# A token-mixing and FP4 feed-forward layer on 8 cores: third token tile folded onto both partition halves, k and v mixed by scaled weights

**Trace summary.** The page is one execution under the profiler, slowest core; times in us unless marked ns, Lnnn a source line. Parts: engine busy times, 40 slices in busy tenths (PEclk is TensorE's granted clock), DMA queues, the critical chain, the costliest instruction groups (busy, mean ns, idle before and its releaser), DMA issues.

```text
span 73.0 us, 1174 instructions; the slowest of 8 cores (71.9 to 73.3 us)
## 1 busy us (share of the span) xinstructions
PE 61.3 (84%) x332; PEld 48.6 (67%) x332; DVE 55.7 (76%) x170; ACT 44.3 (61%) x128; POOL 37.4 (51%) x70
## 2 busy tenths in 40 slices
PE   0991199999999689999979957997999999999920
PEld 0990177688569579998958836775786687575500
DVE  0076842669999997999899969999989999896020
ACT  3303995056689889899896754576657556442300
POOL 5100047024993999649908797830249878432000
PEclk9999999999999999999999999999999999999999
DMA  0999999999600000000000000000000000020201
GB/s 2 266 163 196 298 329 289 367 351 331 241 3 0 0 0 9 13 0 0 0 0 0 0 0 0 9 0 0 0 0 0 0 0 0 0 62 4 62 0 42
DMA packets 2406, 5.55 MB, mean 76 GB/s; under 512 B 440, under 2 KB 1120, under 8 KB 2272
## 3 DMA queue, kind: packets, MB, share of 16 engines
q1 hardware_dynamic: 2256, 5.47, 25.1%
q10 hardware_dynamic: 144, 0.01, 0.1%
HBM read 5.18 MB, written 0.30 MB: 75 GB/s over the span
## 4 chain that ended last, share of the span: by engine, by line
PE 51%; DVE 17%; DMA 10%; ACT 8%; POOL 4%; issue 4%; SPq 1%; DVEq 0%
PE bank L1138 14%; PE bank L1168 11%; DMA patch_t<-in_patches 10%; PE bank L1045 7%; PE bank L1084 4%; POOL ln L335 3%; PE bank L1074 3%; PE bank L1150 3%; DVE gu_nat L714 2%; DVE bank L695 2%; PE bank L1072 2%; PE bank L1076 1%; DVE q_abs L722 1%; ACT own_w L477 1%; ACT q_abs L517 1%
## 5 line engine op out<-in xcount | busy, mean ns | idle before, releaser
L1138 PE MATMUL bank<-gu_t,x_dqt 128*111 128x512 f32 (+3 forms) x54 | 12.6, 380 | 1.3 <-ACT x_dqt L533 1.1
L1045 PE MATMUL bank<-w_t,patch_t 128*111 128x256 f32 (+1 forms) x36 | 11.0, 468 | 3.1 <-DMA patch_t<-in_patches 3.1
L1138 PEld LDWEIGHTS bank<-gu_t,x_dqt 128*111 128x111 f32 (+1 forms) x54 | 8.4, 163 | 4.3 <-ACT x_dqt L533 1.5
L1045 PEld LDWEIGHTS bank<-w_t,patch_t 128*111 128x111 f32 (+1 forms) x36 | 7.3, 209 | 5.7 <-DMA patch_t<-in_patches 3.4
L329 POOL TENSOR_TENSOR gu_nat<-gu_nat,q_scale 128x768 f32<-128x768 f32 (+1 forms) x4 | 5.5, 1384 | 8.0 <-DVE gu_nat L323 7.9
L1168 PE MATMUL bank<-dn_t,h_dqt 128*111 128x256 f32 (+3 forms) x36 | 9.2, 386 | 0.0
L695 DVE TENSOR_REDUCE bank<-gu_nat 128x48 f32<-128x768 f32 (+1 forms) x4 | 3.6, 890 | 6.4 <-DMA gu_nat<-in_w_gate_up 6.4
L1030 PE MATMUL bank<-ident 128*128 128x128 f32 x30 | 5.7, 360 | 2.0 <-POOL cst L344 2.0
L1030 PEld LDWEIGHTS bank<-ident 128*128 128x128 f32 x30 | 5.2, 265 | 2.0 <-POOL cst L344 2.0
L1168 PEld LDWEIGHTS bank<-dn_t,h_dqt 128*111 128x111 f32 (+3 forms) x36 | 5.2, 164 | 2.0 <-issue 1.1
L517 ACT ACTIVATE q_abs<-gu_nat 128x768 bf16<-128x768 f32 (+1 forms) x4 | 3.2, 790 | 5.3 <-DVE gu_nat L714 5.3
(11 more groups left out here) (107 smaller groups left out, 155.7 us busy)
## 6 DMA issues: line engine op xcount, KB each, us to landing
gu_nat<-in_w_gate_up SPq DMA_DIRECT2D x3, 384.0 KB, 8.2
att_t<-in_w_mix SPq DMA_DIRECT2D x1, 1024.0 KB, 10.7
w_t<-in_w_embed SPq DMA_DIRECT2D x2, 384.0 KB, 6.6
dn_nat<-in_w_down SPq DMA_DIRECT2D x1, 704.0 KB, 11.6
patch_t<-in_patches SPq DMA_DIRECT2D x2, 333.0 KB, 7.7
gu_nat<-in_w_gate_up SPq DMA_DIRECT2D x1, 256.0 KB, 8.4
patch_t<-in_patches SPq DMA_DIRECT2D x1, 222.0 KB, 8.4
out<-res SPq DMA_DIRECT2D x2, 96.0 KB
```

What stands on the lines that cost most here:

```text
L1045: nc.tensor.matmul(ps[0:n, 0:C], patch_t[:, at:at + n], w_t[:, c, :], start=(c == 0), stop=False)
L1138: last = nc.tensor.matmul(ps[0:n, 0:2 * cn], x_dqt[a][:, j, k, 0:n], gu_t[w][:, k, 2 * c0:2 * (c0 + cn)], start=(k == a == w == 0), stop=( ...
```

**Old kernel.**

- median of 3 runs: 75.81 us (75.2 to 75.83)
- the profiled execution: 75.1 us, its span 73.3 us (core 0)
- spans of the 8 cores: 71.9 to 73.3 us
- busy in the span: PE 61.6 us (84%), VectorE 55.6 (76%), ScalarE 44.4 (61%), GpSimd 37.4 (51%)
- chain that ended last: PE 44%, VectorE 19%, DMA 12%, ScalarE 8%
- DMA: 5.56 MB, loads over by 21 us

**Task.**

```python
h = concat([cls_token, patches(x) @ W.T + b]) + pos_enc        # 37 tokens per image, 256 features
n = layernorm(h);  xt = layernorm(n, ln_w, ln_b);  x_prev = xt shifted by one token, 0 for the first
K = (xt*mk + x_prev*(1-mk)) @ Wk.T                             # V with mv, Wv; R = sigmoid(... mr, Wr)
S_t = S_{t-1} * decay + K_t;  rwkv = (S * exp(time_first) + K) * V
h = h + n + (R * rwkv) @ Wo.T
x = layernorm(h)
q(a) = blocks of 16 along the last axis, scaled to max/6, rounded to the FP4 grid, scaled back
hid = silu(q(x) @ q(w_gate).T) * (q(x) @ q(w_up).T)            # 704 wide
out = h + q(hid) @ q(w_down).T
```

**Modification.**

- Tiles have 111, 121 and 64 tokens and no longer hold whole images. The position rows come from one load of 74 rows and are spread over the tokens by a 0/1 matrix built on GpSimd, in place of two loads of 128 rows and an addition.
- The third tile is folded in the hidden stage: its 64 tokens stand on both partition halves, the first with one half of a hidden piece, the second with the other. It has two pieces (256 and 96 wide on 128 partitions) in place of three (256, 256 and 192 wide on 74). TensorE fills a folded piece with products whose stationary side is 64 token columns beside 64 columns of zeros, two runs for each piece.
- For k and v the weights are scaled by the mixing vectors, as for r; the token mixing on ScalarE and VectorE is gone, and the k and v products have the own and the shifted part.
- Gate and up lie in natural order, one copy for each transposed weight part in place of several; the second part of the load order is other weight rows than before. The hidden width is cut into four chunks of 128 and two of 96 (before five of 128 and one of 64).
- The product with v is written back into its PSUM bank.
- The orders of TensorE, ScalarE, VectorE and GpSimd are new, PSUM banks are given by an explicit table, and the dummy products that keep TensorE busy are placed anew (WARM is 8 in both). The diff shows TensorE's order and the first part of ScalarE's.

```diff
-FIRST = [j * TI * T for j in range(TILES)]
-COUNT = [min(TI, OWN - j * TI) * T for j in range(TILES)]
-
-STORES = [[(0, n - n % 16), (n - n % 16, n)] for n in COUNT]
+FIRST = [0, 111, 232]
+COUNT = [111, 121, 64]
+LAST = TILES - 1
+HALF = COUNT[LAST]
+
+H_ROWS = COUNT[:LAST] + [2 * HALF]
+
+STORES = [[(r0, r1) for r0, r1 in ((0, n - n % 16), (n - n % 16, n)) if r0 < r1] for n in COUNT]
...
+LAST_PIECES = [(0, 256), (256, 96)]
+LAST_STARTS = [(0, 256), (512, 608)]
+LAST_CHUNKS = [((0, 1), (2, 3)), ((4,), (5,))]
+
+TILE_PIECES = [PIECES] * LAST + [LAST_PIECES]
 PC = 2
 
 
-NU = 2 * IC - 1
-W_PARTS = [(0, 3), (6, 9), (3, 6), (9, NU)]
-
-W_SPANS = [[(0, 0, 384, 0)], [(1, 0, 384, 0)], [(0, 384, 320, 0), (1, 640, 64, 320)], [(1, 384, 256, 0)]]
-DOWN_TURNS = [(0, 2), (2, 4), (4, 5), (5, 6)]
+TOKENS_AT = [0] * LAST + [HALF]
+X_WIDTH = 3 * HALF
+
+
+NU = 2 * INNER // P
+W_PARTS = [(0, 3), (3, 6), (6, 9), (9, NU)]
+DOWN_TURNS = [(0, 2), (2, 4), (4, 6)]
...
+            def selection():
+
+                pool.wait_ge(s_const, CONSTANTS)
+                spread = lambda ap: ap.unsqueeze(1).broadcast_to([SELECTED, SELECT_IMAGES, T])
+                nc.gpsimd.tensor_tensor(select[:, :].rearrange("p (i t) -> p i t", t=T),
+                                        spread(ident[0:SELECTED, 0:T]), spread(ident[0:SELECTED, T:2 * T]),
+                                        ALU.add).then_inc(s_select, 1)
...
-            def own_part(g, m):
-
-                lo, hi = SPAN[g]
-                for j in range(GROUPS[g][0], sum(GROUPS[g])):
-                    bank, used = bank_of("zt", j)
-                    act.wait_ge(free[bank], used + 1)
-                for k in range(KC):
-                    nc.scalar.activation(mixed[:, m, k, lo:hi], xt[:, k, lo:hi], ACT.Copy,
-                                         scale=vec[:, m, k:k + 1]).then_inc(s_mix, 1)
...
             load_vectors()
+            negative_identity()
             magnitude(0)
-            negative_identity()
             decay_tables()
             first_factors()
             weights_out(0, 0)
             weights_out(0, 1)
+            norm(0)
             magnitude(1)
-            norm(0)
+            affine(0)
             residual(0)
-            affine(0)
-            own_part(0, 0)
-            magnitude(2)
+            magnitude(3)
             scale_weights(2)
+            scale_weights(0)
             norm(1)
             residual(1)
-            own_part(0, 1)
+            scale_weights(1)
             norm(2)
             residual(2)
             receptance(0)
+            magnitude(2)
             affine(1)
             affine(2)
-            own_part(1, 0)
-            own_part(1, 1)
-            magnitude(3)
+            weights_out(1, 0)
             magnitude(4)
+            magnitude(5)
             weights_rest(0, 0)
-            weights_rest(0, 1)
-            weights_out(1, 0)
-            weights_out(1, 1)
             receptance(1)
             silu_table()
-            weights_rest(1, 0)
-            magnitude(5)
-            weights_rest(1, 1)
+            weights_out(1, 1)
             x_norm(0)
             keep_residual(0)
+            weights_rest(0, 1)
             weights_out(2, 0)
             weights_out(2, 1)
             weights_out(3, 0)
+            weights_rest(1, 0)
             magnitude(6)
+            weights_out(3, 1)
             weights_rest(2, 0)
-            weights_out(3, 1)
+            weights_rest(1, 1)
+            weights_rest(3, 0)
             weights_rest(2, 1)
-            weights_rest(3, 1)
             x_out(0)
             x_norm(1)
             x_rest(0)
-            weights_rest(3, 0)
+            weights_rest(3, 1)
+            x_norm(2)
...
-            def mix(g, m):
-
-                lo, hi = SPAN[g]
-                dve.wait_ge(s_prep, 1)
-                for k in range(KC):
-                    dve.wait_ge(s_mix, KC * (g * len(TOKEN_MIXED) + TOKEN_MIXED.index("kvr"[m])) + k + 1)
-                    own = mixed[:, m, k, lo:hi].rearrange("p (i t) -> p i t", t=T)[:, :, 1:T]
-                    prev = xt[:, k, lo:hi].rearrange("p (i t) -> p i t", t=T)[:, :, 0:T - 1]
-                    nc.vector.scalar_tensor_tensor(own, prev, one_minus[:, m, k:k + 1], own,
-                                                   ALU.mult, ALU.add).then_inc(s_mixed, 1)
...
-                nc.vector.scalar_tensor_tensor(flat(skv_sb[g]), flat(sk_sb[g]), 0.5, banks[vb][:, 0:KC * WIDTH[g]],
-                                               ALU.mult, ALU.mult).then_inc(free[vb], 1)
+                value = banks[vb][:, 0:KC * WIDTH[g]]
+                nc.vector.scalar_tensor_tensor(value, flat(sk_sb[g]), 0.5, value, ALU.mult, ALU.mult).then_inc(s_kv[g], 1)
 
             def times_receptance(g):
                 vb, vu = bank_of("v", g)
                 rb, ru = bank_of("r", g)
-                dve.wait_ge(free[vb], vu + 1)
+                dve.wait_ge(s_kv[g], KC + 1)
                 dve.wait_ge(free[rb], ru + 1)
-                nc.vector.scalar_tensor_tensor(flat(rkv[g]), flat(r_sb[g]), 1.0, flat(skv_sb[g]),
-                                               ALU.add, ALU.mult).then_inc(s_kv[g], 1)
+                nc.vector.scalar_tensor_tensor(flat(rkv[g]), flat(r_sb[g]), 1.0, banks[vb][:, 0:KC * WIDTH[g]],
+                                               ALU.add, ALU.mult).then_inc(free[vb], 1)
...
-                    pe.wait_ge(s_const, CONSTANTS)
-                    pe.wait_ge(s_pos, 1)
-                nc.tensor.matmul(ps[0:n, 0:C], ident[0:n, 0:n], pos[0:n, :], start=False, stop=True).then_inc(done, 1)
+                    pe.wait_ge(s_select, 1)
+                    pe.wait_ge(s_par, 16)
+                at = FIRST[j] % T
+                nc.tensor.matmul(ps[0:n, 0:C], select[:, at:at + n], pos[:, :], start=False, stop=True).then_inc(done, 1)
...
-                if kind in WEIGHT_MIXED:
-                    pe.wait_ge(s_mixw[m], 2 * KC)
-                    for j in range(GROUPS[g][0], sum(GROUPS[g])):
-                        bank, used = bank_of("zt", j)
-                        pe.wait_ge(free[bank], used + 1)
-                    ps, done = take(kind, g)
-                    images = lambda ap: ap.rearrange("p (i t) -> p i t", t=T)
-                    for d in range(KC):
-                        cols, sum_d = slice(d * P, (d + 1) * P), ps[:, d * w:(d + 1) * w]
-                        nc.tensor.matmul(sum_d, own_w[:, m, 0, cols], xt[:, 0, lo:hi], start=True, stop=False)
-                        for k in range(KC):
-                            nc.tensor.matmul(images(sum_d)[:, :, 1:T], prev_w[:, m, k, cols],
-                                             images(xt[:, k, lo:hi])[:, :, 0:T - 1], start=False, stop=False)
-                        last = nc.tensor.matmul(sum_d, own_w[:, m, 1, cols], xt[:, 1, lo:hi], start=False, stop=True)
-                    last.then_inc(done, 1)
-                    return
-                pe.wait_ge(s_att, 16)
-                pe.wait_ge(s_mixed, KC * (g * len(TOKEN_MIXED) + TOKEN_MIXED.index(kind) + 1))
+                pe.wait_ge(s_mixw[m], 2 * KC)
+                for j in range(GROUPS[g][0], sum(GROUPS[g])):
+                    bank, used = bank_of("zt", j)
+                    pe.wait_ge(free[bank], used + 1)
                 ps, done = take(kind, g)
+                images = lambda ap: ap.rearrange("p (i t) -> p i t", t=T)
                 for d in range(KC):
+                    cols, sum_d = slice(d * P, (d + 1) * P), ps[:, d * w:(d + 1) * w]
+                    nc.tensor.matmul(sum_d, own_w[:, m, 0, cols], xt[:, 0, lo:hi], start=True, stop=False)
                     for k in range(KC):
-                        last = nc.tensor.matmul(ps[:, d * w:(d + 1) * w], att_t[:, m, k, d * P:(d + 1) * P],
-                                                mixed[:, m, k, lo:hi], start=(k == 0), stop=(k == KC - 1))
+                        nc.tensor.matmul(images(sum_d)[:, :, 1:T], prev_w[:, m, k, cols],
+                                         images(xt[:, k, lo:hi])[:, :, 0:T - 1], start=False, stop=False)
+                    last = nc.tensor.matmul(sum_d, own_w[:, m, 1, cols], xt[:, 1, lo:hi], start=False, stop=True)
...
-                for k in range(KC):
-                    for a, w in ((0, 0), (0, 1), (1, 0)):
-                        last = nc.tensor.matmul(ps[0:n, 0:2 * cn], x_dqt[a][:, j, k, 0:n],
-                                                gu_t[w][:, k, 2 * c0:2 * (c0 + cn)],
-                                                start=(k == a == w == 0), stop=((k, a) == (KC - 1, 1)))
+                both = lambda ap: ap.rearrange("p (g c) -> p g c", g=2)
+                runs = [(c0, t0) for c0, t0 in (zip(LAST_STARTS[p], (HALF, 0)) if j == LAST else [(PIECES[p][0], 0)])]
+                order = [(k, a, w, run) for k in range(KC) for a, w in ((0, 0), (0, 1), (1, 0)) for run in runs]
+                for i, (k, a, w, (c0, t0)) in enumerate(order):
```

(158 more changed lines are left out.)

306 lines of the change are left out of this document (137 added, 169 removed), and 13 rows, old and new, of tables (BANK_JOBS, B_ORDER).

**Predicted.** VectorE and TensorE were taken to bound the kernel. Gains of 0.3 us (transposes), 0.5 us (gaps) and 0.3 us (start) gave 75.81 - 1.1 = 74.7 us; with a little kept back for new waits, 74.9 us, range 73.1 to 76.5 us.

**Effect.** Change in run time: +0.79%.

The kernel after the change takes 76.10 us (median of 20 runs), before 75.82 us beside it (20 runs): ratio 1.0079, 95% interval 1.0043 to 1.0114. It is slower by 0.8%, a small loss that is clear of noise; 74.9 us and faster was forecast. The ratio is not the quotient of the two medians (1.004), as it leaves out executions in which the cores of one half of the chip all ran slower.

What follows compares the result with a forecast made beforehand.

Steps and rivals of the forecast that it cites:

- The added work on TensorE is absorbed, the start moves by 1 us at most: Mixing: TensorE gets about 4.2 us of shifted k and v products; first gate-up product stays at 43.0 us within about 1 us.
- the strongest counter-case: Before the second group's v, TensorE's 4.2 us are not absorbed; first gate-up product 1.5 us later, 76.8 us; no separate chance.
- VectorE gets 2.5 us back and comes to its statistics earlier: Mixing: eight operations, about 2.5 us, leave VectorE, so it comes to its statistics with less behind it.
- Scaling the weights on ScalarE makes v late: Ahead of the second group's tokens: eight scalings at 494 ns on ScalarE; v of that group expected some 2.4 us later.
- Folding is worth 0.8 us, as the last stage hangs on TensorE: Third tile, last stage: 0.3 us from fewer transposes and 0.5 us of the gaps in 48 to 60 us.
- The start gives 0.3 us: Kernel start: the smaller position load and the missing add on GpSimd may give 0.3 us.

**Why the prediction was wrong.**

**The main cause.** The kernel is slower because its first gate-up product starts 2.9 us later (43.45 to 46.37 us on core 1, which kept full clock in both kernels), and what the fold and the end give back behind it is less on most cores. TensorE was given 32 more records, 4.2 us, for the shifted products of k and v, in a stretch in which it now has no gap from 8.9 us on. With these products alone left out, the first gate-up product started at 44.16 us on core 2 in place of 46.58 us, and the cores that kept full clock (a mean granted clock of 0.995 or more) had a median span of 71.2 us: 1.9 us below the kernel after the change (73.1 us) and 1.3 us below the kernel before (72.5 us). The kernel's time gained only 0.5%, as six of the eight cores then lost clock. The other way round, with the mixing by scaled weights alone put into the kernel before, the stretch from the first r products to the last v products grew by 4.4 us. With the ten dummy products ahead of them left out of the kernel after the change, the first gate-up product came 0.15 to 1.0 us earlier on three cores at full clock. What remains on core 2, 44.16 us against 43.63 us before, is a path over VectorE, GpSimd and ScalarE through the weights' steps and the second normalization. What the new weight layout and the new tile sizes are worth alone was not measured.

**"The added work on TensorE is absorbed, the start moves by 1 us at most."** This step failed. The added work had been sized rightly: 4.7 us of records, 4.2 us in the chain. But it was set against 1.2 us of idle TensorE between 40 and 44 us, which lies behind it, and against hopes that the new order would free something. Between the first r products and the end of the last v products TensorE had one gap before, of 0.2 us; the 5.8 us of 6 that it was busy between 24 and 30 us were the row to go by. The last v products were forecast 2.4 us later, with the start of the gate-up products unmoved all the same; they ended 4.4 us later (39.85 against 35.49 us). Even the strongest counter-case, a start 1.5 us later, fell short of the 2.9 us.

**"VectorE gets 2.5 us back and comes to its statistics earlier."** True only where it would have bound. Its total went from 55.6 to 54.0 us, since it also took over steps from GpSimd (37.4 to 29.7 us), which had 0.20 us of work from 30 to 36 us on core 1. Yet the exchange itself is not a mistake in the new orders: with the token mixing put back there, the kernel took 78.55 us, 1.038 of before, and TensorE had 0.55 us of work in 36 to 40 us (core 0), as it waited for a path that goes through VectorE. In the old orders the exchange alone cost most: 82.55 us, 1.085 of before, with the first gate-up product at 50.0 us, 6.4 us later than before. 2.0 us of that came as the scalings on ScalarE stood ahead of a residual that freed a PSUM bank, and 4.4 us from TensorE's added work. After the change, with new orders and banks and the rest of the change, it is 2.9 us in place of 6.4.

**"Scaling the weights on ScalarE makes v late."** It does not. Without these eight scalings, and with all products kept, ScalarE started on the third tile's tokens only 0.3 us earlier (24.96 against 25.30 us), and the first gate-up product started at the same time (46.32 us).

**"Folding is worth 0.8 us, as the last stage hangs on TensorE."** The sign was right, the size too small. From the first gate-up product to the last addition core 1 took 25.75 us before and 23.80 us after, 1.95 us less; with only the fold undone in the new kernel it took 26.9 us, and the kernel 79.87 us. The folded tile's gate-up products are as long as forecast. What was mis-sized is the rest. Of the 1.95 us, TensorE's gaps are about 0.7 us (0.8 to 0.1 us; 0.5 us was forecast), the transpositions of the hidden values 0.5 us (0.3 us was forecast), and the down products 0.4 us, for which there was no term: a down step with the chunk of 64 rows took 0.2 us more than one without it (1.91 against 1.73 us for eight records), and no chunk has 64 rows now. Two dummy products more take 0.3 us of it back. The last 0.44 us are no gain: a transposition of down weights that stood behind the first gate-up product now stands ahead of it, and is part of the 2.9 us. That the fold is worth more in the new orders, 3.1 us, is because without it TensorE has 2.3 us of gaps there, 1.25 us of them one wait for the last VectorE step of the third tile; the place of the added steps was not tuned.

**"The start gives 0.3 us."** It gave 2.4 us where the first group's r products start (21.36 against 23.76 us on core 1), and none of it reached the end. The third tile's tokens came no earlier (ScalarE started on them at 25.30 us, before 24.47 us), and ahead of them TensorE runs 2.25 us of dummy products. From 8.87 us on the chain after the change is on TensorE alone.

**The end.** The prediction had no term for the last store. 64 rows go in one transfer, 74 went in two (64 and 10). The part behind the last addition is 2.8 us on all cores; before it was 3.0 to 3.1 us on seven cores and 3.8 us on core 1. One transfer is no gain by itself: with the 74 rows of the kernel before in one, this part was 4.0 to 4.1 us on every core, the queue waited 3.0 us for the landing in place of 1.1 us (core 1), and the kernel took 1.0072 of before.

**The sum.** On core 1 it is + 2.9 us ahead of the first gate-up product, - 1.95 us behind it and - 1.0 us at the end, near nothing (both spans are 73.0 us). On cores 2 and 3 the end gives only 0.2 and 0.3 us, and the spans are 0.8 and 0.3 us longer. Over all executions the median span of the cores at full clock (0.995 or more) went from 72.5 to 73.1 us, + 0.6 us, and the measured difference is + 0.6 us by the ratio.

**What to carry to other kernels.**

Moving work from an engine that is 92% busy to one that is 96% busy in the same stretch (VectorE 5.55 of 6 us, TensorE 5.78) pays only as far as the receiver has gaps ahead of the point where both meet: count those, not the idle time behind it. A new way of computing and its order of work are one change: put into the old order, the mixing by scaled weights moved the first gate-up product by 6.4 us, and 2.0 us of that came from where its scalings stood and not from TensorE's added work. And halving the elementwise work of the last tile can be worth more than TensorE's full windows suggest: undone in the new order it cost 3.1 us, and 2.2 us of that were gaps of TensorE, most of them near the end, where it has no other work left to put in.

**What the hardware showed that I had not expected.**

- Taking 4.2 us of work from TensorE gained about 2 us on two cores and nothing on the other six: after a gap of 2.07 us on core 3, with 1.93 us of work in 4 us, the granted clock was 0.61 in the next 4 us, a mix of 1.2 and 2.4 GHz; on core 2, with the same gap and 2.26 us of work, it stayed at 1.00. The Trainium skill, "TensorE: Matmul & The Clock Gate", section "Part 1: The HAM clock gate (the "warmup" mystery)", says that the clock follows how busy the engine has been and warns that the same kernel can differ from run to run. The fall agrees with that; the difference here is one between cores of one execution.
- A store of 74 rows in one transfer landed later than 64 and 10 rows in two: the queue waited 3.0 us against 1.1 us. While it ran, from 71 to 73 us on core 1, the mean busy share of the core's 16 DMA engines was 0.12 to 0.13, as much as two engines make; with 64 and 10 rows it was 0.29 from 71.0 to 71.5 us. The Trainium skill, "DMA: Bandwidth & Descriptors", section "Why a DMA increments its semaphore by 16 and not by 1", states that a transfer uses the largest number of engines up to 16 that divides its row counts. By that rule 74 rows use 2 engines and 64 rows 16; the waits and the share of 0.12 to 0.13 agree with it.
